# Softmax denominators in four column groups, paired up gathers, router products in two column halves

### What does this kernel compute?

```python
# attention: 2 heads of 64, LayerNorm before, RMS norm of q and k
xn = layernorm(layernorm(x), ln_g, ln_b)
q, k, v = heads(xn @ Wq.T), heads(xn @ Wk.T), heads(xn @ Wv.T)
q, k = rmsnorm(q, q_gamma) * 64 ** -0.5, rmsnorm(k, k_gamma)
attn = softmax(einsum('bhid,bhjd->bhij', q, k))
x = x + layernorm(einsum('bhij,bhjd->bhid', attn, v) @ Wo.T + bo)

# experts: 64 experts, the best 2 of each of 128 rows of 1024 values
def kmoe(x_flat, W_router, A, B, scale, bias):
    logits = x_flat @ W_router.T
    vals, idx = top_k(logits, 2)
    probs = softmax(vals)
    Y = einsum('nkoi,nij,nkpj->nkop', A[idx], x_flat.reshape(-1, d_in1, d_in2), B[idx])
    return einsum('nkop,nk->nop', Y, probs).reshape(-1, d_out) * scale + bias

h = gelu(kmoe(layernorm(x).reshape(-1, 1024), W_up, A_up, B_up, ...))      # 32x32 -> 64x64
y = kmoe(h, W_down, A_down, B_down, ...)                                    # 64x64 -> 32x32
out = x + layernorm(y.reshape(1024, 128))
```

### What does the change do?

The denominators of two key tiles are made in one step. The block of ones is 32 columns wide instead of 64, so that the two heads of the two tiles go to the four groups of 32 output columns, one after the other in the instruction stream; there are 4 such steps for each half r instead of 8. The step waits for the exponentials of both tiles, and the pick matrix that collects denominators for "sel" adds the two partial sums of each head. The gathers of the even and the odd row half are issued one directly behind the other, after the banks of both have been waited for. The router products alternate between two halves of 64 output columns, and VectorE adds the halves: a copy and an addition stand where a copy stood. The list PROGRAM is given anew in a different order. The diff, with the list cut:

```diff
--- before.py
+++ after.py
@@ -70,24 +70,23 @@
-values.0.1 kT.0.1 qT.0.1 scores.0.3 den.0.1 scores.0.4 tables.0.1 values.0.2 scores.0.5 den.0.2 values.0.3 den.0.3 center.0.0 den.0.4 scores.0.6
-tables.0.2 den.0.5 tables.0.3 values.0.4 tables.0.4 scores.0.7 den.0.6 tables.0.5 scores.1.0 den.0.7 values.0.5 values.0.6 dcopy.0.0 values.0.7
-sel.0.0 tables.0.6 scores.1.1 den.1.0 back.0.0 ocopy.0.0 oT.0.0 den.1.1 wo.0.0 norm_y.0.0 scores.1.2 values.1.0 values.1.1 norm_y.0.1 scores.1.3
...
-gather_b.1.3 turn_a.1.0 dlogits.0.2 gather_a.1.1 gather_a.1.2 dlogits.0.3 stage1.1.0 top2.0.1 stage1.1.1 gather_a.1.3 turn_a.1.1 route.0.1 turn_a.1.2
-turn_a.1.3 dgather_a.0.0 dgather_a.0.1 dgather_a.0.2 prob.0.1 stage1.1.2 dgather_b.0.0 dgather_a.0.3 dgather_b.0.1 stage2.1.0 stage2.1.1 gelu.1.0
...
+values.0.2 scores.0.3 parts.0.1 tables.0.1 kT.0.1 den.0.0 den.0.1 scores.0.4 scores.0.5 values.0.3 scores.0.6 scores.0.7 tables.0.2 qT.0.1 values.0.4
+center.0.0 values.0.5 values.0.6 den.0.2 den.0.3 dcopy.0.0 tables.0.3 scores.1.0 sel.0.0 values.0.7 tables.0.4 back.0.0 ocopy.0.0 values.1.0
+scores.1.1 oT.0.0 wo.0.0 scores.1.2 scores.1.3 values.1.1 den.1.0 tables.0.5 norm_y.0.0 den.1.1 norm_y.0.1 norm_y.0.2 norm_y.0.3 scores.1.4 scores.1.5
...
+x_bd.1.1 gather_b.1.1 gather_b.1.2 slotp.1.0 dlogits.0.0 dlogits.0.1 dlogits.0.2 gather_a.1.0 gather_a.1.1 gather_b.1.3 dlogits.0.3 turn_a.1.0
+top2.0.1 gather_a.1.2 stage1.1.0 stage1.1.1 route.0.1 stage1.1.2 dgather_b.0.0 gather_a.1.3 turn_a.1.1 dgather_a.0.0 turn_a.1.2 prob.0.1 dgather_b.0.1
+turn_a.1.3 dgather_a.0.1 dgather_b.0.2 dgather_a.0.2 dgather_b.0.3 stage2.1.0 gelu.1.0 spread.0.0 stage2.1.1 cols.1.0 stage1.1.3 gelu.1.1 stage2.1.2
...
@@ -127,24 +126,32 @@
 _first, _last = PROGRAM.index(("scores", 0, 0)), PROGRAM.index(("scores", 1, T - 1))
 for _at, (_step, _r, _i) in enumerate(PROGRAM):
     _seen[_step] = NTH[_step, _r, _i] = _seen.get(_step, 0) + 1
-    _banks = []
-    if _step == "scores":
-        _banks = [[0, 1], [2, 3]][_i % 2]
-    elif _step == "dstage2":
-        _banks = [] if _i else min([[0, 1], [2, 3], [4, 5]], key=lambda pair: max(_released[b] for b in pair))
-    elif emptiers(_step, _r, _i):
-        if _step != "dlogits" or _i == 0:
-            _free = [4, 5] if _first < _at < _last else [0, 1, 2, 3, 4, 5]
-            if _at > PROGRAM.index(("dcopy", 1, 0)):
-                _free.append(DEN_BANK)
-            _banks = [min(_free, key=lambda b: _released[b])]
-        if _step != "dlogits" or _i == DLOGITS - 1:
-            CLOSED[_step, _r, 0 if _step == "dlogits" else _i] = len(CLOSED) + 1
-    if _banks:
-        BANKS[_step, _r, _i] = _banks
-        BEFORE[_step, _r, _i] = list(dict.fromkeys(_user[b] for b in _banks if b in _user))
-        for _b in _banks:
-            _user[_b], _released[_b] = (_step, _r, _i), max(_at, _place[EMPTIED_AT.get(_step, lambda r, i: (_step, r, i))(_r, _i)])
+    _fills = [(_step, _r, _i)]
+    if _step in ("gather_b", "gather_a"):
+        _fills = [] if _i % 2 else [(_step, _r, _i), (_step, _r, _i + 1)]
+    _taken = []
+    for _key in _fills:
+        _banks = []
+        if _step == "scores":
+            _banks = [[0, 1], [2, 3]][_i % 2]
+        elif _step == "dstage2":
+            _banks = [] if _i else min([[0, 1], [2, 3], [4, 5]], key=lambda pair: max(_released[b] for b in pair))
+        elif emptiers(*_key):
+            if _step != "dlogits" or _i == 0:
+                _free = [4, 5] if _first < _at < _last else [0, 1, 2, 3, 4, 5]
+                if _at > PROGRAM.index(("dcopy", 1, 0)):
+                    _free.append(DEN_BANK)
+                _banks = [min([b for b in _free if b not in _taken], key=lambda b: _released[b])]
+            if _step != "dlogits" or _i == DLOGITS - 1:
+                CLOSED[_step, _r, 0 if _step == "dlogits" else _key[2]] = len(CLOSED) + 1
+        if _banks:
+            BANKS[_key] = _banks
+            BEFORE.setdefault((_step, _r, _i), []).extend(_user[b] for b in _banks if b in _user)
+            for _b in _banks:
+                _user[_b], _released[_b] = _key, max(_at, _place[EMPTIED_AT.get(_step, lambda r, i: (_step, r, i))(_r, _key[2])])
+            _taken += _banks
+    if (_step, _r, _i) in BEFORE:
+        BEFORE[_step, _r, _i] = list(dict.fromkeys(BEFORE[_step, _r, _i]))
     _fill = fill_emptied_by(_step, _r, _i)
     if _fill:
         for _who in emptiers(*_fill):
@@ -165,7 +172,7 @@
         wo = out_w[:, 0, :]
         gam = sb("gam", [P, 4])
         gqk, gcol = sb("gqk", [P, C]), sb("gcol", [P, 1])
-        ones = sb("ones", [P, DH])
+        ones, den_pick = sb("ones", [P, D1]), sb("den_pick", [P, HEADS])
         wup = sb("wup", [P, T, E])
         wdn = sb("wdn", [P, D1, E])
         biases, bias_left = [sb(name, [P, F1 + D1 + C]) for name in ("biases", "bias_left")]
@@ -221,7 +228,7 @@
         gamma_rows = ydn[1][:, 0:2, :]
 
 
-        lg = sb("lg", [HT, E])
+        lg, lg_odd = [sb(name, [HT, E]) for name in ("lg", "lg_odd")]
         m8, i8, idx = sb("m8", [HT, 8]), sb("i8", [HT, 8], U32), sb("idx", [HT, 2])
         gap, prob = sb("gap", [HT, 2, 2, 4]), sb("prob", [HT, 2, 2, 2])
         oh = [[sb(f"oh{r}{la}", [HT, 2, P]) for la in range(2)] for r in range(2)]
@@ -399,7 +406,7 @@
                     if n >= SLOTS:
                         before = divmod(n - SLOTS, T)
                         act.wait_ge(S["pv_filled"], NTH["values", before[0], before[1]])
-                        act.wait_ge(S["den_filled"], NTH["den", before[0], before[1]])
+                        act.wait_ge(S["den_filled"], NTH["den", before[0], before[1] // 2])
                     act.wait_ge(S["scores_filled"], n + 1)
                     A.activation(pT[:, n % SLOTS, :, :].rearrange("p h q -> p (h q)"), bank_pair(step, r, i), ACT.Exp, bias=shift[:, 0:1],
                                  scale=exp_scale[:, 0:1]).then_inc(S["probs_ready"], 1)
@@ -410,7 +417,7 @@
                     if r == 1:
 
                         act.wait_ge(S["ring_filled"], CLOSED["sel", 0, 0])
-                    act.wait_ge(S["den_filled"], T * (r + 1))
+                    act.wait_ge(S["den_filled"], T // 2 * (r + 1))
                     copy(den[:, :], bank_at(DEN_BANK)).then_inc(S["den_copied"], 1)
                 elif step == "ocopy":
                     act.wait_ge(S["pv_filled"], T * (r + 1))
@@ -485,6 +492,7 @@
                 dve.wait_ge(s_first, 32)
                 dve.wait_ge(s_gammas, 16)
                 setup(V.memset(ones[:, :], 1.0))
+                setup(V.tensor_tensor(den_pick[:, :], ident[:, 0:DH:D1], ident[:, DH:P:D1], ALU.add))
 
                 setup.then(V.tensor_tensor(gqk[:, :], gamma_rows[:, 0, :], gamma_rows[:, 1, :], ALU.mult))
                 setup(V.tensor_reduce(ms[:, 0:1], gqk[:, :], AX.X, ALU.max))
@@ -571,7 +579,9 @@
 
             def top2(r, la):
                 stage_name = "dlogits" if la else "logits"
-                emptied(V.tensor_copy(lg[:, :], filled(stage_name, r, 0)[0:HT, 0:E]))
+                bank = filled(stage_name, r, 0)
+                chain.then(V.tensor_copy(lg_odd[:, :], bank[half(1), 0:E]))
+                emptied(V.tensor_tensor(lg[:, :], bank[half(0), 0:E], lg_odd[:, :], ALU.add))
                 dve.wait_ge(S["ring_by_D"], EMPTIED[stage_name, r, 0]["D"])
                 chain.then(V.max(m8[:, :], lg[:, :]))
                 V.tensor_tensor(gap[:, r, la, 0:1], m8[:, 1:2], m8[:, 0:1], ALU.subtract).then_inc(S["gap_ready"], 1)
@@ -833,25 +843,35 @@
                         for h in range(HEADS):
                             last = M(pair[:, BANK * h:BANK * h + BANK], k[half(h), keys], q[half(h), at], start=n == 0, stop=n == 2)
                     last.then_inc(S["scores_filled"], 1)
-                elif step in ("values", "den"):
+                elif step == "values":
                     if r == 0 and i == 0:
                         pe.wait_ge(s_setup, 1)
-                    if r == 0 and i % TH == 0 and step == "values":
+                    if r == 0 and i % TH == 0:
                         emptied("qkv", 0, i + TH - 1)
                     if r == 1 and i == 0:
-                        pe.wait_ge(S["heads_ready" if step == "values" else "den_copied"], 1)
+                        pe.wait_ge(S["heads_ready"], 1)
                     n = T * r + i
                     pe.wait_ge(S["probs_ready"], n + 1)
-                    bank, first, final = bank_at(O_BANK if step == "values" else DEN_BANK), i == 0, i == T - 1
                     for h in range(HEADS):
-                        last = M(bank[half(h), :], vv[:, i, DH * h:DH * h + DH] if step == "values" else ones[:, :], pT[:, n % SLOTS, h, :],
-                                 start=first, stop=final)
-                    last.then_inc(S["pv_filled" if step == "values" else "den_filled"], 1)
+                        last = M(bank_at(O_BANK)[half(h), :], vv[:, i, DH * h:DH * h + DH], pT[:, n % SLOTS, h, :], start=i == 0, stop=i == T - 1)
```

(64 more changed lines are left out.)

### Where does the old version spend its time?

One profiled execution on the slowest core, in us unless ns is written; L12 is line 12 of the kernel. 1 busy time (PEld: TensorE's weight loads), 2 busy tenths in 40 slices (PEclk: granted clock), 3 DMA queues, 4 the chain that ended last, 5 costly groups with the idle time before them and its releaser, 6 DMA issues.

```text
span 164.8 us, 4894 instructions; the slowest of 8 cores (162.8 to 164.8 us)
## 1 busy us (share of the span) xinstructions
PE 135.1 (82%) x2108; PEld 80.1 (49%) x2108; DVE 103.7 (63%) x332; ACT 82.0 (50%) x128; POOL 9.8 (6%) x13
## 2 busy tenths in 40 slices
PE   0049678999999999969999989899799999689600
PEld 0025332332245223532565666456777999678600
DVE  0487679899216890565686757998816725156481
ACT  3043686762524455992135469986738801452110
POOL 4000000019500000000000000000000000000300
PEclk9999999999999999995999999999999999999985
DMA  5899994000000000000000000000000000000202
GB/s 95 202 276 213 220 230 203 4 0 0 0 0 4 0 0 2 0 0 4 2 0 4 0 4 0 0 4 0 4 4 4 6 0 8 4 4 4 51 16 66
DMA packets 2853, 6.75 MB, mean 41 GB/s; under 512 B 784, under 2 KB 1424, under 8 KB 2448
## 3 DMA queue, kind: packets, MB, share of 16 engines
q1 hardware_dynamic: 2256, 6.05, 15.1%
q10 hardware_dynamic: 576, 0.40, 1.4%
HBM read 5.92 MB, written 0.52 MB: 39 GB/s over the span
## 4 chain that ended last, share of the span: by engine, by line
PE 72%; DVE 9%; ACT 8%; issue 4%; DMA 3%; SPq 0%; DVEq 0%; ACTq 0%
PE psum L847 17%; PE psum L909 7%; PE psum L834 7%; PE psum L992 5%; PE psum L942 5%; PE psum L976 5%; PE psum L933 5%; PE psum L921 4%; DMA xin<-in_x 3%; PE psum L815 3%; PE psum L956 2%; PE psum L966 1%; ACT x_bd L362 1%; PE psum L854 1%; PE psum L925 1%
## 5 line engine op out<-in xcount | busy, mean ns | idle before, releaser
L404 ACT ACTIVATE pT<-psum,shift,exp_scale 128x1024 f32<-128x1024 f32 x16 | 19.2, 1205 | 20.4 <-PE psum L834 20.4
L847 PE MATMUL psum<-pT,early 128*64 128x512 f32 x64 | 17.7, 653 | 0.0
L847 PE MATMUL psum<-pT,ones 128*64 128x512 f32 x64 | 16.8, 610 | 0.7 <-ACT pT L404 0.7
L909 PE MATMUL psum<-up_tab,hot_up 64*128 64x512 f32 x32 | 14.5, 642 | 0.0
L992 PE MATMUL psum<-late 64*32 64x32 f32 x512 | 9.2, 193 | 1.6 <-issue 1.6
L362 ACT ACTIVATE x_bd<-xt 32x256 f32<-32x256 f32 x16 | 10.3, 642 | 0.2
L699 DVE STREAM_TRANSPOSE early<-psum 128x512 f32<-128x512 f32 x8 | 8.2, 1054 | 3.4 <-PE psum L909 3.3
L808 PE MATMUL psum<-cst,xn 128*128 128x128 f32 x8 | 1.7, 350 | 10.4 <-ACT xn L376 10.4
L992 PEld LDWEIGHTS psum<-late 64*32 64x32 f32 x512 | 8.7, 110 | 2.7 <-issue 2.5
L454 ACT ACTIVATE rows_a<-psum,slot_prob 128x512 f32<-128x512 f32 x8 | 5.5, 688 | 8.3 <-PE psum L909 7.4
L921 PEld LDWEIGHTS psum<-early,x_bd 64*64 64x64 f32 x256 | 8.0, 135 | 3.2 <-issue 2.3
(11 more groups left out here) (153 smaller groups left out, 235.1 us busy)
## 6 DMA issues: line engine op xcount, KB each, us to landing
late<-in_a_down SPq DMA_DIRECT2D x2, 512.0 KB, 11.8
late<-in_b_down SPq DMA_DIRECT2D x2, 512.0 KB, 15.5
wdn<-in_w_down SPq DMA_DIRECT2D x1, 1024.0 KB, 18.0
xin<-in_x SPq DMA_DIRECT2D x4, 128.0 KB, 5.1
up_tab<-in_a_up SPq DMA_DIRECT2D x1, 512.0 KB, 6.4
up_tab<-in_b_up SPq DMA_DIRECT2D x1, 512.0 KB, 9.4
out<-ydn SPq DMA_DIRECT2D x4, 128.0 KB, 2.4
cst<-in_shape_consts SPq DMA_DIRECT2D x1, 272.0 KB, 16.0
```

Source lines behind the costliest of these rows:

```text
L404: A.activation(pT[:, n % SLOTS, :, :].rearrange("p h q -> p (h q)"), bank_pair(step, r, i), ACT.Exp, bias=shift[:, 0:1], scale=exp_scale[: ...
L847: last = M(bank[half(h), :], vv[:, i, DH * h:DH * h + DH] if step == "values" else ones[:, :], pT[:, n % SLOTS, h, :], start=first, stop=f ...
L909: close(M(begin(step, r, i), hot_up[r][rows, :, :, :].rearrange("e s k g -> e (s k g)"), up_tab[table][rows, at:at + BANK], start=True, st ...
```

### What were the times without the change?

| what | value |
| --- | --- |
| time, median of 3 runs | 167.25 us (167.13 to 167.31) |
| time of the profiled execution | 166.56 us |
| its span on the slowest core | 164.8 us (all cores 162.8 to 164.8) |
| TensorE matmuls busy | 135.1 us, 82% of the span |
| VectorE busy | 103.7 us, 63% |
| ScalarE busy | 82.0 us, 50% |
| chain that ended last, by engine | TensorE 72%, VectorE 9%, ScalarE 8%, issue 4%, DMA 3% |
| denominators on TensorE | 64 records, 16.8 us |
| up gathers on TensorE | 32 records, 14.5 us |
| logits and dlogits on TensorE | 32 and 128 records, 2.2 us and 4.6 + 3.9 us |

### Did it help?

The kernel now needs 7.2% less time.

The changed kernel takes 155.25 us (median of 4, 154.43 to 156.01) against 167.23 us before: ratio 0.9283, 95% interval 0.9235 to 0.9331, 12.0 us less. The forecast was 156.3 us. In some executions a die or a single core runs at a lower clock and takes some per cent longer; the times and ratios here leave these out.

The account below looks back on a forecast made before the run. The prediction took TensorE as the bound where the change acts, through attention and the up gathers. Its terms summed to -12.9 us, less 2 us given back, about -11: 156.3 us, range 152.5 to 161.0.

Parts of the forecast that it names:

- That matmuls on different parts of the array run side by side: Denominators, gathers: a denominator step of two tiles in four column groups should last about 1.1 us instead of 2.16.
- Denominators, -7 us: Attention: fourteen tiles lie ahead of the last scores; half of their 15.1 us goes, less what later places shift back.
- Gathers of the first half, -3 us: Up gathers, first half: one pair is already adjacent; pairing the other six saves 3 x (2.24 - 1.22) us.
- Between the two dlogits, -1.5 us, because VectorE is the bound there: First dlogits and second gathers: TensorE loses about 3 us, but VectorE is busy 12.96 of 14.50, so -1.5 us.
- Second dlogits, -1.9 us: Second dlogits, on the chain with 3.88 us: in two column halves they take half, -1.9 us.
- An additional VectorE instruction, +0.5 us for two of them: Each "top2" gets one more VectorE instruction of about 0.23 us; two of them count, +0.5 us.
- 2 us given back to waits for exponentials, transposes and bank pairs: No single place: with shorter TensorE work these waits come out from under it; 2 us of the gain lost, an estimate.

### Why was the prediction right, and where it was not?

The main cause: three groups of matmuls (softmax denominators, up gathers, router products) share the TensorE array where they used to follow each other, on a path that TensorE bounds, and a new order of the steps keeps other work ready for the time that this frees. Neither does it alone. With the packing in the old order the kernel took 162.83 us (ratio 0.9767), with the new order and no packing 166.10 us (0.996), with both 155.25 us (0.9283).

- *That matmuls on different parts of the array run side by side* held, four column groups included. Two key tiles of denominators take 0.98 us of TensorE (1.96 us for two steps) in four groups and 1.80 in two. "TensorEngine Tiling (Array Packing)" of the Trainium skill says under Key Properties that different tiles can execute weight loads and matmuls in parallel; the trace agrees with these numbers.
- *Denominators, -7 us.* Attention got 7.9 us shorter, but the packing did not make all of it: taken back alone it costs 4.64 us of attention, and put into the old order it gains 4.4 (37.57 us against 41.95). The new order by itself gains 3.3 there (38.67 us): it moves a denominator step and a few other matmuls behind the last scores.
- *Gathers of the first half, -3 us.* Taking the overlap away cost 0.87 + 1.28 = 2.15 us in that part. A second gain was not in the sum at all, though the row that the prediction read for this stretch shows a clock of 0.91: before, the clock fell to its lower level on seven of eight cores, which cost about 1.7 us there (17.57 against 15.91 us on the core whose clock stayed up). In the changed kernel it stays at full. That is the order's doing: with the new order alone no core's clock fell there, with the packing alone seven of eight did. What makes it fall is open: TensorE waits about 1.4 us just before, but as long on the core that stayed up.
- *Between the two dlogits, -1.5 us, because VectorE is the bound there.* Taken back one at a time, the packings were worth 0.80 us for the router and 0.66 for the gathers. But all undone together they cost 2.5 us (26.41 against 23.90), and the stretch got 3.5 us shorter. In the old order the packing gained at most 0.5 us there, since TensorE waits 2.07 and 1.70 us.
- *Second dlogits, -1.9 us* held to the tenth, 3.95 to 2.09 us, *but not to the end*: with the router products back in one column half the tail behind them was about 1.1 us shorter.
- *An additional VectorE instruction, +0.5 us for two of them.* The copy and the addition stand in the chain with 0.24 and 0.23 us where one copy of 0.23 stood, but no run measured the addition by itself.
- *2 us given back to waits for exponentials, transposes and bank pairs.* The size was too small and the place was wrong. The tail, from the second dlogits to the last matmul, lost 3.2 us. Its large holes wait for instructions: leaving out 128 pairs of weight load and matmul, 2.2 us of work, made it 3.74 us shorter. The new order by itself makes the tail 2.3 us longer and the packing by itself 1.9, so these don't add.

So the step that failed is that the order had no term: the sum took what packing saves as saved, wherever the steps stand. In the new order that holds: taken back one at a time the packings cost 5.0, 3.3 and 2.5 us, all three undone together 10.9, which is the forecast (with the denominators 2 us too high and the 2 us given back against it). In the old order the same packing gave 3.9 us. That the order itself could be left out of the sum was luck: its gains (3.3 us in attention, 1.1 behind it thanks to the clock, 1.0 between the dlogits) nearly cancel with what it costs (2.0 us up to the first dlogits, 2.3 in the tail). Which moves in the list matter was not tested.

### What carries over to other kernels?

When matmuls are packed, the time that they free can turn into waits unless the order gives TensorE other work there; forecast the packing and the order together, and test each alone before crediting either. Look at the granted clock next to every long wait: a stretch at half clock is a cost that may vanish, or appear, with a change that isn't about it. Where many small matmuls follow each other, count instructions as well as busy time, since a saving there can come back as a hole.

### What did the runs show of the hardware?

TensorE's instructions arrive in blocks, and the rate of the blocks was a limit in the tail. The page of the changed kernel counts 16 packets with 0.26 MB on the instruction queue q8, 16 KB each. The DMA view of the changed kernel, from 118 to 146 us in 40 slices of 0.7 us, shows them in the tail (each lone 23 is one block; the large numbers in the middle are a store):

```profile
GB/s 0 0 0 0 0 23 0 0 0 0 23 0 0 0 0 23 0 0 0 0 0 23 0 0 0 59 228 100 3 9 0 0 23 0 0 0 0 0 0 0
...
q8 instruction: 6, 0.10, 1.4%
```

The blocks lie 3.5 to 4.2 us apart; a sixth lies under the store. Two of them start 1.1 us behind a hole's end (the holes that end at 123.90 and 139.53), and the last two long holes end about 1.4 us behind a block's arrival. 128 pairs of the down layer's last step take 2.2 us, less than a block takes to come, so TensorE runs dry once a block. That q8 brings TensorE's instructions is shown by leaving out 128 of these pairs: q8 then has 15 packets on every core, and the tail loses 3.74 us. When the next block is asked for is not shown.

"Runtime: NRT & Kernel Launch" of the Trainium skill says in Instruction fetch mechanics that the engine's memory is refilled in 16 KiB blocks of 256 instructions, the next one fetched while the current one executes, and that crossing a block's boundary is mostly hidden. The size agrees with the trace: 16 KB a packet, and 128 pairs, 256 instructions, between the last two holes. "Hidden" does not hold here, with holes of 1.57 and 1.24 us, and the measurement decides.
